# A three-row product of layer 1 gets operands of all 128 rows

## The diff under test

Both operands of the product of line 908 are taken over all 128 rows in place of rows 96 to 98. The rows that were not in it before are set to zero once, at the start, by two further clears on GpSimd. The sum that is computed is the same.

```diff
@@ -494,7 +494,7 @@
             for ap, value in ((ones[:, :], 1.0), (half_power[:, :], -0.5), (KS[:, :, KN:], 0.0), (KS[STACK:ROWS, :, :], 1.0),
-                              (lift[STACK:ROWS, :, :], 1.0), (qreg[:, :, H * T:], 0.0), (qreg[STACK:ROWS, :, :], 1.0), (lift[STACK:STACK + 1, :, :], 0.0),
+                              (lift[:, :, :], 0.0), (lifts[:, :, :], 0.0), (lift[STACK:ROWS, :, :], 1.0), (qreg[:, :, H * T:], 0.0), (qreg[STACK:ROWS, :, :], 1.0), (lift[STACK:STACK + 1, :, :], 0.0),
@@ -905,7 +905,7 @@
                     pe.matmul(ps[0:CW, 0:GW], ctxT[s % 2][:, cols], qt[s % 2][:, g * GW:(g + 1) * GW], start=True, stop=False)
-                    mm = pe.matmul(ps[0:CW, 0:GW], lift[STACK:ROWS, int(c == CT - 1), :], lifts[STACK:ROWS, g % 2, :],
+                    mm = pe.matmul(ps[0:CW, 0:GW], lift[:, int(c == CT - 1), :], lifts[:, g % 2, :],
                                    start=False, stop=True)
```

## What the kernel has to compute

```python
def _L1_xattn_ref(x, context, Wq, Wk, Wv, Wo):
    H = 16
    DH = 64
    q = (x @ Wq).reshape(B, L, H, DH).transpose(0, 2, 1, 3)
    k = (context @ Wk).reshape(B, R, H, DH).transpose(0, 2, 1, 3)
    v = (context @ Wv).reshape(B, R, H, DH).transpose(0, 2, 1, 3)
    scores = jnp.einsum('bhld,bhrd->bhlr', q, k) * SCALE
    attn = jax.nn.softmax(scores, axis=-1)
    out = jnp.einsum('bhlr,bhrd->bhld', attn, v)
    out = out.transpose(0, 2, 1, 3).reshape(B, L, INNER)
    return out @ Wo
```

## Where the time went without the edit

| | |
|---|---|
| median of 3 runs | 2659.59 us (2659.38 to 2678.28) |
| profiled execution, its own time | 2651.99 us |
| span of the profile | 2650.1 us |
| mean granted TensorE clock | 0.973 of full |
| TensorE busy (PE) | 2437.2 us, 92% |
| weight loads (PEld) | 1433.3 us, 54% |
| VectorE (DVE) | 1729.3 us, 65% |
| ScalarE (ACT) | 1174.0 us, 44% |
| GpSimd (POOL) | 742.4 us, 28% |
| the chain that ended last: PE / DVE / ACT | 73% / 12% / 4% |

### Its profile

One profiled execution on the slowest core, in us unless ns is written; L12 is line 12 of the kernel. 1 busy time (PEld: TensorE's weight loads), 2 busy tenths in 40 slices (PEclk: granted clock), 3 DMA queues, 4 the chain that ended last, 5 costly groups with the idle time before them and its releaser, 6 DMA issues.

```text
span 2650.1 us, 47098 instructions
## 1 busy us (share of the span) xinstructions
PE 2437.2 (92%) x17158; PEld 1433.3 (54%) x17158; DVE 1729.3 (65%) x4125; ACT 1174.0 (44%) x2530; POOL 742.4 (28%) x759
## 2 busy tenths in 40 slices
PE   3898988999999999999999998888889899999998
PEld 0456666664544444444444444456656566666666
DVE  0577777784455555555656556688888887777774
ACT  2576666553222222222222324466655555555552
POOL 3221111004445454545545553311111111111000
PEclk9899999999999999999999998899999999999997
DMA  2442222200001010101101030333222322222210
GB/s 79 121 135 66 63 64 67 69 24 30 24 21 44 20 44 20 44 21 44 40 24 52 13 103 26 98 108 90 74 72 64 90 73 74 74 74 74 62 36 3
DMA packets 55474, 154.08 MB, mean 58 GB/s; under 512 B 12700, under 2 KB 17764, under 8 KB 52684
## 3 DMA queue, kind: packets, MB, share of 16 engines
q1 hardware_dynamic: 55244, 151.06, 19.7%
HBM read 123.76 MB, written 27.06 MB: 57 GB/s over the span
## 4 chain that ended last, share of the span: by engine, by line
PE 73%; DVE 12%; issue 6%; ACT 4%; POOL 3%; DMA 1%; SPq 1%; DVEq 0%; ACTq 0%; POOLq 0%
PE bank L956 11%; PE bank L907 9%; PE bank L871 7%; PE bank L935 7%; PE bank L914 5%; DVE mxp L1616 4%; PE bank L769 4%; PE bank L760 4%; PE bank L803 4%; PE bank L908 4%; PE bank L869 3%; PE bank L659 2%; PE bank L632 2%; PE bank L912 2%; PE bank L944 2%
## 5 line engine op out<-in xcount | busy, mean ns | idle before, releaser
L1183 ACT ACTIVATE P<-bank 128x400 f32<-128x400 f32 x1536 | 759.5, 504 | 1371.3 <-PE bank L908 734.9
L1616 DVE TENSOR_REDUCE mxp<-bank 100x1 f32<-100x482 f32 x1152 | 745.8, 656 | 564.1 <-PE bank L869 383.4
L871 PE MATMUL bank<-KS,qreg 97*128 97x482 bf16 x1152 | 439.7, 382 | 81.0 <-DVE mxp L1616 55.6
L598 POOL TENSOR_TENSOR accP<-accP,P 128x400 f32<-128x400 f32 x352 | 364.6, 1036 | 481.6 <-ACT P L1183 480.9
L914 PE MATMUL bank<-qreg,KS 99*128 99x200 bf16 x2304 | 399.1, 255 | 3.5 <-ACT P L1183 1.7
L956 PE MATMUL bank<-P,vreg 128*128 128x400 f32 x768 | 344.1, 544 | 0.0
L1612 DVE CUSTOM_DVE_ANT_0 early<-bank,early 100x482 f32<-100x482 f32 x384 | 246.8, 656 | 104.7 <-PE bank L871 97.9
L914 PEld LDWEIGHTS bank<-qreg,KS 99*128 99x128 bf16 x2304 | 219.8, 101 | 167.2 <-issue 42.7
L935 PE MATMUL bank<-P,vreg 128*32 128x300 f32 (+1 forms) x4608 | 278.8, 351 | 3.3
L871 PEld LDWEIGHTS bank<-KS,qreg 97*128 97x128 bf16 x1152 | 117.6, 102 | 174.7 <-DVE mxp L1616 98.4
L504 POOL TENSOR_TENSOR rstd_S<-rstd_S,half_power 100x1 f32<-100x1 f32 x32 | 17.6, 549 | 690.0 <-DVE rstd_S L1248 689.8
(11 more groups left out here) (222 smaller groups left out, 3434.1 us busy)
## 6 DMA issues: line engine op xcount, KB each, us to landing
KS<-scratch_k SPq DMA_DIRECT2D x288, 90.4 KB
KS<-scratch_odd SPq DMA_DIRECT2D x288, 90.4 KB
ctxT<-in_ctxT SPq DMA_DIRECT2D x31, 768.0 KB, 4.5
scratch_k<-kpreg SPq DMA_DIRECT2D x12, 1084.5 KB, 4.8
scratch_odd<-kpreg SPq DMA_DIRECT2D x12, 1084.5 KB, 4.9
switch_w<-in_swq SPq DMA_DIRECT2D x8, 1280.0 KB, 5.6
switch_w<-in_swv SPq DMA_DIRECT2D x8, 1280.0 KB, 5.7
vreg<-in_ctxN SPq DMA_DIRECT2D x8, 768.0 KB, 4.2
```

Of the source, the lines that this page charges most:

```text
L598: pool.tensor_tensor(dst, dst, src, ALU.add).then_inc(*did("p_added", s, g, c))
L871: mm = pe.matmul(dst, qreg[0:BIAS_ROW + 1, t % 2, own], KS[0:BIAS_ROW + 1, h // 2, cols], start=True, stop=True)
L1183: act.activation(P[0:CW, n, :], bank[c % 2][0:CW, 0:GW], ACT.Exp).then_inc(*did("exp", s, g, c))
L1616: V_.reduce_max(mxp[:, GH * g + i, ch:ch + 1], src, AX).then_inc(*did("max_chunk", t, n))
```

## Forecast, written ahead of the run

The prediction took TensorE to bound layer 1's cross-attention: 2660 us, less 119 us for the switches around line 908, plus 11 us of waits, gave 2552 us, 8 times in 10 between 2532 and 2590 us.

## Timing with the edit

Change in run time: -2.6%.

The changed kernel takes 2592.47 us (median of 4 runs, 2582.89 to 2604.43), the kernel before beside it 2664.04 us (4 runs). The ratio is 0.9736, with a 95% interval from 0.9699 to 0.9773: 2.6% faster, about 72 us.

What follows compares the result with a forecast made beforehand.

Steps and rivals of the forecast that it cites:

- TensorE sets the time in layer 1: Cross-attention of layer 1: TensorE busy 99.18 of 100 us from 700 to 800 us, so its savings come off the end.
- A switch of rows costs 0.31 us, in three gaps: Around line 908: gaps of 0.43, 0.27 and 0.44 us, 1.14 in all, 0.31 above 0.33 + 0.17 + 0.33.
- 384 times 0.31 us, 119 us less: Line 908, 8 slots x 48 steps: with all 128 rows every switch goes, saving 119 us.
- 11 us come back as waits: Layer 1: VectorE and GpSimd have shorter steps for the same work; 11 us return where switch products run beside their additions.
- The other side: Line 908: gaps come from same bank or type change; exposed 128-row loads add 38 us, 2698 us; slower by over 1%: 0.02.

## Afterwards

### Why the direction was right and the time was missed

The forecast was 2552 us, in a range from 2532 to 2590 us; the changed kernel took 2592.47 us. Its direction and its cause held, its size did not. The price of one short product was multiplied by all 384 of them, although only 284 stand in the order it was read from, and 5 us and more came back through the clock, for which the forecast had no term.

**The main cause.** The product that adds the maxima (line 908) used three rows of the array between products of 128. Each change of the part of the array in use kept the next weights from being loaded ahead, and the three starts around this product came about 0.10 us later each. With 128 rows, layer 1 took 937 us instead of 1017 us. With rows 0 to 98 it took 938 us and the kernel 2589.3 us, with rows 64 to 127 it took 1015 us and the kernel 2670.0 us, and with the two clears alone 1015 us and 2663.1 us. So it is which part is used (64 rows are as bad as three, 99 as good as 128), not how empty the operand is, nor its type, nor the bank it adds to: type and bank were the same in all of these. Nor is it the first row: other products of 64 rows that begin at row 0 (lines 705 and 811) start 0.30 us behind line 869, and products of 128 rows 0.204 us. The Trainium skill, TensorEngine Tiling (Array Packing), section Key Properties, says that a change of the tiling mode drains TensorE. The traces agree that a change between 3 or 64 rows and 128 costs time: 1.14 us from the second pass of line 907 to the second pass of line 956 with it, 0.84 us without it.

**TensorE sets the time in layer 1.** This held. It was busy for 1004 of 1018 us there, and the saving did come off the end: layer 1 is 80 us shorter.

**A switch of rows costs 0.31 us, in three gaps.** I read this from one step: line 907, line 908, then the two passes of line 956. It held where they stand in that order. The medians went from 0.432, 0.268 and 0.440 us to 0.336, 0.169 and 0.336 us, 0.30 us in all.

**384 times 0.31 us, 119 us less.** This is the step that failed: the saving was 98 us. I took one step of the kernel for all of them. Line 956 follows line 908 only 284 times of 384. In 34 cases line 869 follows, with two gaps to win and not three (0.70 us went to 0.505 us). In 63 cases products follow whose weights are 3 or 64 columns wide (lines 888 and 964); there the distance behind line 908 stayed at 0.26 us, and the pass of line 956 behind line 888 stayed at 0.44 us, so only the first gap closed. Something else seems to change there, perhaps the columns in use; no run separates it. The sum is 284 x 0.30 + 34 x 0.20 + 66 x 0.096 = 98 us, 21 us less than forecast.

**11 us come back as waits.** Too little, and in part another thing: 12 us came back as waits, and 5 us through the clock. TensorE's idle time in layer 1 rose from 13.2 to 25.3 us. Of these 12 us, 8 are TensorE's waits for the maxima at line 869 (us in total, times, longest), before and after:

```profile
PE bank L869 <- DVE mxp L1616: 9.6, 12, 2.0
...
PE bank L869 <- DVE mxp L1616: 17.7, 6, 3.0
```

Before, there were two short waits in each of six slots, 0.31 us behind a VectorE sum of 2.9 us and mostly 1.26 us further on (once 1.96, once 0.81 us). After, there is one of 2.96 us behind that sum. TensorE arrives earlier there, and the VectorE multiplication ahead of the sum takes 1.92 us where it took 0.72 us (why is not shown). I had expected VectorE to do the same work in shorter steps and overlooked how long it would go without a maximum. The other 4 us are smaller waits, mostly at the end of layer 1. Behind four of the six waits of 2.96 us the granted clock fell from 2.4 to 1.2 GHz, 13.7 us in layer 1 where the kernel before had 3.4 us: 5 us more. It wasn't chance: the three profiles with the gaps closed (128 or 99 rows) and that sum whole had 13.7 us each, the three with the gaps open (3 or 64 rows) 3.4, 0 and 0 us. With the sum in two halves, in one profile, the longest wait was 1.62 us, the lower clock was gone from layer 1, and it took 925.3 us. The Trainium skill, TensorE: Matmul & The Clock Gate, section "HAM oscillation — how this bites in real kernels", describes idle gaps of TensorE that bring its clock down; this trace agrees, with shorter gaps than the page speaks of, 2.96 us ahead of the clock's fall. So 98 - 12 - 5 = 81 us, against 79.9 us measured in layer 1.

**The rest.** The forecast started from 2660 us, and the kernel before has its median at 2664 us. In the profile the stretch ahead of layer 1 was 17 us longer, with 82 us at the lower clock against 48 us. Nothing in it was changed but the clears, and with the clears alone that stretch had 82 us at the lower clock and was as long (607.9 us), while the timed kernel was as fast as before. The profile of before was a fortunate one: 2651.99 us, where its runs go from 2649 to 2685 us. The 12 runs of the changed kernel and of its like with 99 rows have a median of 2589 us, 75 us below 2664, and not 80.

The clock accounts for the difference. By their mean granted clocks (0.965, and 0.970 in 19 runs of the kernel before) these runs spent about 183 us at the lower level and those of before 160 us. Half of the 23 us is 12 us, 5 of them in layer 1. With half of the time at the lower level taken off each run, the means are 2584.0 and 2498.5 us: 85.5 us apart, which is the saving of 98 us less 12 us of waits. Whether the other 7 us of clock belong to the change or to scatter stays open. Ten runs with 64 rows in line 908, as slow as the kernel before, had 171 us at the lower level, and ten with the clears alone 157 us.

**The other side.** The rival, that the gaps came from the shared bank or from the change of type, with 2698 us as its forecast, is refuted by the runs with 99 and with 64 rows.

### What to carry to other kernels

A small product between large ones should use the same part of the array's rows as its neighbours do, padded with zeros where needed. The rows of zeros cost nothing here (335 ns for the product against 339), and the short operand cost 0.10 us three times over. The distance between starts beside the time of one product shows whether a load ran ahead. Count how often each neighbour follows before multiplying a gap by the number of products. And when TensorE gets faster, look for the longest single operation of the engine it waits for: cut in two so that the urgent work goes between, that operation gave 12 us in layer 1 here, about half of it by the clock.

### What the runs showed of the hardware that was not expected

A product of 64 rows among products of 128 costs as much as one of 3 rows: the starts are 0.432, 0.270 and 0.440 us apart against 0.432, 0.268 and 0.440. The price has three parts, about 0.10 us each: ahead of the odd product, behind it, and in the first pass of what follows. That third part was there behind the transposes of line 888 in every kernel too (0.440 us).

Weight loads of 128 columns in bf16 took 91 ns with 3 rows, 93 ns with 64 rows and 98 ns with 99 or 128 rows; rows are nearly free there also.

Behind one wait of about 2.96 us (2.93 with 99 rows) in a stretch where TensorE was otherwise busy the clock fell in four cases of six, in each of three profiles. Behind waits of up to 1.65 us it never fell in layer 1, and behind one of 1.96 us it did, in the kernel before.
